# First stage of a decoder kernel: split-operand projections, a recurrence product kept in PSUM, and a new order of the slots

### What is the reference?

```python
# attention: each projection is layer-normalized
def _proj_ln(x, W, b, g, beta):
    y = jnp.einsum('blc,cd->bld', x, W) + b
    ...
    return (y - mu) * jax.lax.rsqrt(var + EPS) * g + beta
values, k, q = ...                      # _proj_ln with Wv, Wk, Wq
attn = jax.nn.softmax(jnp.einsum('blc,bLc->blL', k, q), axis=-1)
out = jnp.einsum('blL,bLc->blc', attn, values) + input_sequence
# decay recurrence over the sequence, k = v = ctx
r = 0.9 * r + k[t] * v[t]
out[t] = q[t] * r
# the two calls
x = x + attn(_layernorm(x), ...)
x = x + recurrence(_layernorm(x), ctx_1024, ctx_1024)
# then: mixture of experts, attention, cross attention, mixture of experts
```

### What does the change do?

The weights `w` and the transposed input are split into a high part, rounded to float32r, and a low part, the remainder in float32r. Each projection becomes the sum of three products, high by low, low by high, high by high. ScalarE writes the high part of the input, VectorE subtracts it from the PSUM bank at once ("in low"). The recurrence product is written back into its PSUM bank, which now comes free after the second pass. "x2 sums" and "x2 add" go behind "ln sq", "in T" and "in low" in the order. The renamed semaphores (`prod_ready` for `x2_ready` and the like) are left out of the diff.

```diff
@@ buffers
+        wh, wl = sb("wh", [P, C, 3 * D], F32R), sb("wl", [P, C, 3 * D], F32R)
-        xn, xnT, res = sbn("xn", 2, [P, T, D]), sbn("xnT", 2, [P, C, S]), sbn("res", 3, [P, T, D])
+        xn, res = sbn("xn", 2, [P, T, D]), sbn("res", 3, [P, T, D])
+        xh, xl = sbn("xh", 2, [P, C, S], F32R), sbn("xl", 2, [P, C, S], F32R)
-        prod = sbn("prod", 2, [P, T, D])
@@ order
-            "in stats", "x2 kv", "route logits", "in norm", "sco scores", "x2 sums", "x2 add", "ln sq", "in T",
+            "in stats", "x2 kv", "route logits", "in norm", "sco scores", "ln sq", "in T", "in low", "x2 sums", "x2 add",
             "x2 stats", "sco exp", "route ranks", "in qk0", "ln scale", "sco prT", "ln kT", "in qk1", "x2 norm",
             "sco inv", "sco att", "ln qT", "x2 T", "sco stats", "x2 pass", "in v")
@@ ScalarE
+            act.wait_ge(w_centred, 6)
+            s.activation(wh[:, :, :], w[:, :, :], ACT.Copy).then_inc(w_high, 1)
-                s.activation(xnT[b % 2][:, :, :], halves(bank_of("in T")), ACT.Copy).then_inc(taken("in T"), 1)
+                s.activation(xh[b % 2][:, :, :], halves(bank_of("in T")), ACT.Copy).then_inc(xT_high, 1)
@@ VectorE
+            def take_xT_low(b):
+                dve.wait_ge(xT_high, b + 1)
+                v.tensor_tensor(xl[b % 2][:, :, :], halves(bank_of("in T")), xh[b % 2][:, :, :].bitcast(F32), ALU.subtract)\
+                    .then_inc(taken("in T"), 1)
             def recur(b):
                 for t in range(T):
-                    last = v.scalar_tensor_tensor(prod[b % 2][:, t, :], x1[b % 3][:, t, :], mv3[b % 2][:, t, 0:1],
-                                                  halves(bank_of("x2 sums"))[:, t, :], ALU.subtract, ALU.mult)
-                last.then_inc(taken("x2 sums"), 1)
+                    sums = halves(bank_of("x2 sums"))[:, t, :]
+                    last = v.scalar_tensor_tensor(sums, x1[b % 3][:, t, :], mv3[b % 2][:, t, 0:1], sums, ALU.subtract, ALU.mult)
+                last.then_inc(prod_ready, 1)
             def add2(b):
                 for t in range(T):
-                    last = v.scalar_tensor_tensor(x2[b % 3][:, t, :], prod[b % 2][:, t, :], rs3[b % 2][:, t:t + 1],
+                    last = v.scalar_tensor_tensor(x2[b % 3][:, t, :], halves(bank_of("x2 sums"))[:, t, :], rs3[b % 2][:, t:t + 1],
                                                   x1[b % 3][:, t, :], ALU.mult, ALU.add)
-                last.then_inc(x2_ready, 1)
+                last.then_inc(taken("x2 sums"), 1)
-            dve.wait_ge(w_centred, 6)
+            dve.wait_ge(w_high, 1)
+            v.tensor_tensor(wl[:, :, :], w[:, :, :], wh[:, :, :].bitcast(F32), ALU.subtract).then_inc(w_split, 1)
@@ TensorE
+            def split_products(out, t, cols, b):
+                for c in range(C):
+                    for n, (x, w_) in enumerate(((xh, wl), (xl, wh), (xh, wh))):
+                        last = t_.matmul(out, x[b % 2][:, c, t * P:(t + 1) * P], w_[:, c, cols],
+                                         start=c == 0 and n == 0, stop=c == C - 1 and n == 2)
+                return last
             def project_qk(t, b):
-                for c in range(C):
-                    last = t_.matmul(bank_of(part)[:, :], xnT[b % 2][:, c, t * P:(t + 1) * P], w[:, c, 0:2 * D],
-                                     start=c == 0, stop=c == C - 1)
-                last.then_inc(full(part), 1)
+                split_products(bank_of(part)[:, :], t, slice(0, 2 * D), b).then_inc(full(part), 1)
             def project_v(b):
-                products(bank_of("in v"), xnT[b % 2], w[:, :, 2 * D:3 * D]).then_inc(full("in v"), 1)
+                for t in range(T):
+                    last = split_products(halves(bank_of("in v"))[:, t, :], t, slice(2 * D, 3 * D), b)
+                last.then_inc(full("in v"), 1)
```

More of the change, by code:

```diff
@@ L169, in phase_a @@
         var, rstd, xn_ready, res_ready = sem("var"), sem("rstd"), sem("xn_ready"), sem("res_ready")
+        w_high, w_split, xT_high = sem("w_high"), sem("w_split"), sem("xT_high")
         squares, qkv_rstd, qk_scaled, v_scaled, vn_ready = [sem(n) for n in ("squares", "qkv_rstd", "qk_scaled", "v_scaled", "vn_ready")]
@@ L172, in phase_a @@
         var3, rstd3 = sem("var3"), sem("rstd3")
-        kv_ready, x2_ready, var4, rstd4 = sem("kv_ready"), sem("x2_ready"), sem("var4"), sem("rstd4")
+        kv_ready, prod_ready, var4, rstd4 = sem("kv_ready"), sem("prod_ready"), sem("var4"), sem("rstd4")
         x2n_ready, x3_ready = sem("x2n_ready"), sem("x3_ready")
@@ L237, in store_x2 @@
             def store_x2(b):
-                sync.wait_ge(x2_ready, b + 1)
+                wait_taken(sync, "x2 sums", b)
                 sync.dma_start(x2_rows[b], x2[b % 3][:, :, :]).then_inc(x2_stored[b % 3], 16)
@@ L387, in _, with take_xT_high @@
                               allow_slow_non_contiguous=True).then_inc(columns_in, 16)
-            def take_xnT(b):
+            act.wait_ge(w_centred, 6)
+            s.activation(wh[:, :, :], w[:, :, :], ACT.Copy).then_inc(w_high, 1)
+            def take_xT_high(b):
                 wait_full(act, "in T", b)
@@ L470, in take_x2nT @@
                 s.activation(x2nT[b % 2][:, :, :], halves(bank_of("x2 T")), ACT.Copy).then_inc(taken("x2 T"), 1)
-            slots({"in T": take_xnT, "ln sq": square_qkv, "ln scale": scale_qkv,
+            slots({"in T": take_xT_high, "ln sq": square_qkv, "ln scale": scale_qkv,
                    "ln qT": partial(take_T, "ln qT", qT, gqT, bqT), "ln kT": partial(take_T, "ln kT", kT, gkT, bkT),
@@ L550, in recur @@
                 for t in range(T):
-                    last = v.scalar_tensor_tensor(prod[b % 2][:, t, :], x1[b % 3][:, t, :], mv3[b % 2][:, t, 0:1],
-                                                  halves(bank_of("x2 sums"))[:, t, :], ALU.subtract, ALU.mult)
-                last.then_inc(taken("x2 sums"), 1)
+                    sums = halves(bank_of("x2 sums"))[:, t, :]
+                    last = v.scalar_tensor_tensor(sums, x1[b % 3][:, t, :], mv3[b % 2][:, t, 0:1], sums, ALU.subtract, ALU.mult)
+                last.then_inc(prod_ready, 1)
             def add2(b):
                 dve.wait_ge(rstd3, b + 1)
-                wait_taken(dve, "x2 sums", b)
+                dve.wait_ge(prod_ready, b + 1)
                 if b >= 3:
@@ L561, in add2 @@
                 for t in range(T):
-                    last = v.scalar_tensor_tensor(x2[b % 3][:, t, :], prod[b % 2][:, t, :], rs3[b % 2][:, t:t + 1],
+                    last = v.scalar_tensor_tensor(x2[b % 3][:, t, :], halves(bank_of("x2 sums"))[:, t, :], rs3[b % 2][:, t:t + 1],
                                                   x1[b % 3][:, t, :], ALU.mult, ALU.add)
-                last.then_inc(x2_ready, 1)
+                last.then_inc(taken("x2 sums"), 1)
             def stats4(b):
-                dve.wait_ge(x2_ready, b + 1)
+                wait_taken(dve, "x2 sums", b)
                 if b >= 2:
@@ L637, in _ @@
             dve.wait_ge(consts, CONSTS)
-            dve.wait_ge(w_centred, 6)
-            slots({"in stats": stats, "in norm": norm, "in qk0": partial(take_qk, 0), "in qk1": partial(take_qk, 1),
+            dve.wait_ge(w_high, 1)
+            v.tensor_tensor(wl[:, :, :], w[:, :, :], wh[:, :, :].bitcast(F32), ALU.subtract).then_inc(w_split, 1)
+            slots({"in stats": stats, "in norm": norm, "in low": take_xT_low, "in qk0": partial(take_qk, 0), "in qk1": partial(take_qk, 1),
                    "in v": take_v, "sco scores": score_max, "sco inv": invert, "sco att": attend, "sco stats": stats3,
@@ L663, in _ @@
             pe.wait_ge(consts, CONSTS)
-            pe.wait_ge(w_centred, 6)
             pe.wait_ge(rows_in, 64)
@@ L674, in project_qk @@
                 wait_free(pe, part, b)
+                if b == 0:
+                    pe.wait_ge(w_split, 1)
                 wait_taken(pe, "in T", b)
-                for c in range(C):
-                    last = t_.matmul(bank_of(part)[:, :], xnT[b % 2][:, c, t * P:(t + 1) * P], w[:, c, 0:2 * D],
-                                     start=c == 0, stop=c == C - 1)
-                last.then_inc(full(part), 1)
+                split_products(bank_of(part)[:, :], t, slice(0, 2 * D), b).then_inc(full(part), 1)
             def project_v(b):
```

### What does the profiler show before the change?

How to read it: one execution, slowest core, us unless ns; L and a number is a source line. 1 busy time by engine, 2 the same in 40 slices (tenths; PEclk the granted TensorE clock), 3 DMA queues, 4 the chain that set the end, 5 groups by cost and what they waited for, 6 DMA issues and landing times. The chain is left out here.

```text
span 2732.5 us, 49486 instructions
## 1 busy us (share of the span) xinstructions
PE 2354.2 (86%) x16048; PEld 1842.8 (67%) x16048; DVE 1869.3 (68%) x4490; ACT 1643.3 (60%) x3283; POOL 1352.9 (50%) x1313
## 2 busy tenths in 40 slices
PE   5999999669999958999999999986999898599881
PEld 3667676559999835565665656654787777599881
DVE  3888888545656437777777777772777777477783
ACT  3777777545555426776766767663444343388883
POOL 4777777453334255455454545521556565202556
PEclk9999999779999978999999999996999999799996
DMA  2222222152222001111111111113233433355896
GB/s 62 73 67 74 70 71 66 40 168 73 86 65 66 18 29 32 42 39 43 41 41 42 38 42 39 33 39 127 86 117 121 137 124 107 128 160 181 275 279 199
DMA packets 236524, 241.65 MB, mean 88 GB/s; under 512 B 36926, under 2 KB 222528, under 8 KB 236144
## 3 DMA queue, kind: packets, MB, share of 16 engines
q1 hardware_dynamic: 214704, 192.11, 23.0%
q0 software_dynamic: 20480, 46.39, 5.3%
q10 hardware_dynamic: 1088, 0.00, 0.0%
HBM read 132.78 MB, written 101.25 MB: 86 GB/s over the span
## 5 line engine op out<-in xcount | busy, mean ns | idle before, releaser
L1554 DVE TENSOR_REDUCE f_nm<-f_raw 128x4 f32<-128x1024 f32 x256 | 312.8, 1222 | 107.5 <-PE f_raw L1667 104.6
L1390 POOL TENSOR_TENSOR f_hm<-f_hm,f_mhalf 128x64 f32<-128x64 f32 x32 | 366.4, 11449 | 2.7
L1459 ACT ACTIVATE f_PT<-f_sco 128x1024 f32<-128x1024 f32 x256 | 262.2, 1024 | 99.1 <-PE f_sco L1684 98.7
L2399 POOL DMA_INDIRECT d_pick<-expert_out,e_out_slots x128 | 133.2, 1041 | 221.7 <-DMA expert_out<-d_eo 135.7
L916 ACT ACTIVATE b_hT<-b_H,b_b1r 128x512 f32<-128x512 f32 x128 | 88.4, 691 | 162.4 <-PE b_H L1046 147.0
L1684 PE MATMUL f_sco<-f_q4T,f_k4T 64*128 64x256 f32 x1024 | 130.9, 336 | 51.0 <-DMA f_q4T<-f_nmT 36.6
L1925 POOL DMA_INDIRECT expert_in<-g_xm,e_slots x128 | 129.8, 1014 | 40.2 <-issue 37.0
L677 PE MATMUL a_bank<-a_w,a_xnT 128*128 128x512 f32 x256 | 127.1, 621 | 21.9 <-ACT a_xnT L394 21.9
L1061 PE MATMUL b_O<-b_w2l,b_hTh 128*128 128x256 f32 x512 | 145.9, 285 | 0.0
L1061 PE MATMUL b_O<-b_w2h,b_hTh 128*128 128x256 f32 x512 | 144.7, 283 | 0.0
L1061 PE MATMUL b_O<-b_w2h,b_hTl 128*128 128x256 f32 x512 | 143.6, 280 | 0.0
(11 more groups left out here) (368 smaller groups left out, 7722.3 us busy)
## 6 DMA issues: line engine op xcount, KB each, us to landing
e_xs<-expert_in SPq DMA_DIRECT2D x85, 256.0 KB, 3.3
expert_out<-d_eo SPq DMA_DIRECT2D x85, 256.0 KB, 2.5
x_scratch<-a_x SPq DMA_DIRECT2D x64, 256.0 KB, 3.1
b_w<-in_L_ffn_W_dram SPq DMA_DIRECT2D x16, 1024.0 KB, 5.7
a_x<-in_x_dram SPq DMA_DIRECT2D x32, 256.0 KB, 3.8
a_cx<-in_ctx_dram SPq DMA_DIRECT2D x32, 256.0 KB, 3.4
f_x<-x_scratch SPq DMA_DIRECT2D x32, 256.0 KB, 2.7
f_q4T<-f_nmT SPq DMA_DIRECT2D x128, 64.0 KB, 2.3
```

What stands on the lines that cost most here:

```text
L1390: g.tensor_tensor(hm[b % 2][:, :], hm[b % 2][:, :], mhalf[:, :], ALU.pow).then_inc(hroot, 1)
L1459: s.activation(PT[n % 3][:, t, :, :], heads(SCO), ACT.Exp, scale=float(DH) ** -0.5).then_inc(probs_ready, 1)
L1554: v.tensor_reduce(nm[:, t, g * HG:(g + 1) * HG], heads(RAW), AX.X, ALU.max, negate=True)\
L2399: g.indirect_dma_start(pick[b % GR][:, t, c, :], None, ex.eo_d[k], bass.IndirectOffsetOnAxis(ap=ex.out_slots[:, b, t, c:c + 1], axis=0), b ...
```

### How long did it take before?

| | before |
|---|---|
| time, median of 3 runs | 2748.13 us (2747.97 to 2748.63) |
| span of the profiled execution | 2732.5 us |
| granted TensorE clock, 60 to 500 us | 1.00 |
| VectorE's take of the value projection, two successive rounds | starts at 300.52 and 315.58 us |
| decay sums in the round between | start at 302.94 us |
| busy in 150 to 300 us: PE, PEld | 138.09, 102.17 us |
| busy in 150 to 300 us: DVE, ACT, POOL | 126.66, 117.82, 108.53 us |

### Faster or slower?

The kernel needs nearly the same time, 0.33% less.

The changed kernel takes 2738.94 us (median of 20 runs, 2731.28 to 2753.81); the kernel before took 2747.87 us in the same comparison. The ratio is 0.9967, with a 95% interval of 0.9956 to 0.9978: 6 to 12 us faster. The time lies 1 us from the predicted 2738 us and inside its range.

What follows compares the result with a forecast made beforehand. TensorE and the loop feeding it bound the first stage: 1.0 us saved, 0.7 lost, perhaps 0.1 gained, net 0.4 over 31 rounds, 12 us, less about 3 at the start: 2739, with the tail 2738 us; range 2720 to 2762.

Steps and rivals of the forecast that it cites:

- slack behind the second recurrence pass: First stage, VectorE: the pass falls from 2.68 to about 0.9 us, but what follows starts perhaps only 0.1 us earlier.
- TensorE's 1.0 us of saved passes: First-stage projections and value product: exact float32 passes of 5.2 us a round become 4.2 us, saving TensorE 1.0 us.
- The delay of 0.7 us: First stage: the low part, priced at 0.69 us between ScalarE's copy and the projections, starts these 0.7 us later each round.
- The hole ahead of the transposes: First stage, TensorE: transposes don't move, so the decay sums' old place before them becomes a hole of about 1.6 us.
- The net of 0.4 us a round: First stage: net gain of 0.4 us a round, over 31 rounds 12 us.
- the delay of 3 us at the start: Kernel start: splitting the weights delays the first round by about 3 us.
- The other side: First stage: the new hole lowers the granted clock, over 1 us in most rounds, about 2770 us; slower by over 0.2%: 0.24.

### Why was the prediction right in its sum and wrong in its path?

**The main cause.** The first stage ends 9.8 us sooner, and the kernel takes 0.9967 of its time. A steady round, the distance between two of VectorE's takes of the value product, went from 15.05 to 14.60 us. Most of this comes from keeping the recurrence product in PSUM. Done alone in the kernel before, that took the steady round to 14.77 us, 0.28 of the 0.45, and the time to 0.9981 (0.9967 to 0.9995). With the product put back to SBUF in the changed kernel, the round was 15.15 us and the time 1.0016 (0.9997 to 1.0034) of before: the whole gain was gone.

The second pass over the product, which reads two SBUF tiles when the product lies there, took 2.68 us while GpSimd added the residual, and 0.88 us with the product in PSUM beside the same adds. In the changed kernel with the product in SBUF it began later and met only the end of GpSimd's adds: its first half took about 1.02 us, its second half, behind them, 0.47. The Trainium skill, SBUF — State Buffer, section Who interferes with whom, states that a VectorE instruction with two SBUF inputs contends with a GpSimd instruction that reads SBUF, and that one with at most one SBUF input, outside the two-port performance modes, doesn't. The 2.68, 0.88 and 0.47 us agree.

Behind that pass lies a chain: statistics of x2, GpSimd's root, ScalarE's normalized x2, TensorE's transposes of it, the value product. TensorE waited for it in the kernel before, 0.26 to 0.28 us in most rounds.

**The step that failed.** The prediction said that VectorE had slack behind the second recurrence pass, so that its speed would be worth perhaps 0.1 us, and booked the gain as TensorE's 1.0 us less the low part's 0.7 us. There was no slack. The pass was sized right, at about 0.9 us, and what follows it does start only slightly earlier, 7.98 us after the take of the value product instead of 8.17; but this path, and not TensorE's work on the projections, sets the round of the changed kernel. The pass's time in PSUM was worth 0.28 us a round alone and 0.55 us with the rest of the change in place, where the pass with the product in SBUF took 1.42 us instead of 0.88.

The reason is in the kernel before: the x2 transposes start 0.71 us behind the group ahead of them, where a group without a wait takes 0.43. The idle column and the waits view hardly show this. The Trainium skill, Perfetto Trace Analysis, section Tensor Engine Instruction, states that the profiler estimates a matmul's end. Here the modelled end, 0.60 us after the start, covered most of a gap that only the starts show.

**TensorE's 1.0 us of saved passes.** By the starts of groups it was about 0.8 us: the two query-key groups last 1.47 and 1.48 us instead of 1.79 and 1.72, the value product 1.50 instead of 1.73. The old passes add up to 5.24 us, as the prediction had it (5.2); the new ones to 4.45 instead of 4.2, since the first product of a group starts 0.31 us ahead of the second (0.20 for the value product), and only the others 0.23 (0.12). Little of the 0.8 us reaches the round. Against the kernel with only the product in PSUM, the projections start 0.71 us later and the value product starts at the same place, 12.86 us after the take instead of 12.84; only the value product's own 0.2 us remains, 14.57 against 14.77. Leaving out another third of the query and key products, four at 0.23 us each, left the round at 14.56 us.

**The delay of 0.7 us** of the projections was right in size: they start 6.27 us after the take, 5.54 before. The prediction put all of it to the low part. With the split left out and the new order kept they start at 6.02 already, as the decay sums and rank products stand ahead of them on TensorE. With the split kept and the sums ahead of the transposes on TensorE alone they start at 6.27 too, behind the low part: either one alone delays them. **The hole ahead of the transposes** was right too, 1.60 us. Filling it again, with the decay sums first on TensorE alone, left the undisturbed round at 14.59 us.

**The net of 0.4 us a round** came out at 0.45, **the delay of 3 us at the start** at 3.04 (the first take at 33.55 instead of 30.51), and the time at 2738.94 us. That the sum agrees so well is luck: the PSUM product was worth 0.28 us instead of 0.1, split and order together 0.17 instead of 0.3, and the two errors nearly cancel.

**Split and order need each other.** With the product in PSUM, the split in the old order makes a round of 15.06 us at full clock, the new order without the split 14.97, both together 14.60, neither 14.77. Together they gain 0.17 us a round, some 5 us in 31 rounds, and give 4.0 us back at the start (first take at 33.55 against 29.52) and more in rounds at a lower clock. By the profiled executions the first stage ended at 535.13 us with all parts and at 533.61 us with the PSUM product alone. The intervals of the two times, 0.9956 to 0.9978 and 0.9967 to 0.9995 of before, overlap, so whether split and order bring anything on top stays open.

**The other side**, a clock that falls because of the new hole of about 1.6 us, hardly happened: with holes of 1.50 to 1.71 us the clock stayed up in 27 of 28 steady rounds, and it fell in the one round where the hole had grown to 1.98. That round took 15.95 us instead of 14.60, so the price of over 1 us was right; the granted clock from 60 to 500 us was 0.99. In the split's old order on all engines, with the hole ahead of the projections, 22 of 28 rounds were hit and the time was 1.0149 of before.

### What carries over to other kernels?

Follow each chain that crosses engines to the point where it meets TensorE again, and measure the distance between the starts of groups there: a wait of 0.3 us in every round can hide under modelled matmul ends. Here, work taken from TensorE ahead of such a meeting point gained nothing while the chain arrived later, and work taken from the chain gained until TensorE set the round. A VectorE pass over two SBUF tiles beside a busy GpSimd is worth a look even where VectorE seems to have time; one operand left in PSUM made it three times as fast here. When a sum agrees, test its terms: two errors had cancelled in this one.

### What did the runs show of the hardware?

A half of the second recurrence pass (128x256) over two SBUF tiles took 1.23 and 1.49 us in most rounds of the kernel before, beside GpSimd's residual adds, and 0.48 us in its last three rounds, which have no such add. With one operand in PSUM it took 0.48 us beside the same adds.

The longest hole of TensorE did not by itself tell how often the granted clock fell. In the changed kernel a single hole of 1.50 to 1.71 us ahead of the transposes left it at 2.4 GHz in 27 of 28 rounds, and in the round where the hole was 1.98 us it fell to half, 1.2 GHz. Two of its variants, with the product in SBUF and with fewer query and key products, had one such round each, with holes of 2.02 and 1.93 us. With the new order and exact float32 projections the longest hole was 1.90 us, and no steady round had a fall. With the decay sums moved into that hole on TensorE alone, the holes of a round were at most 0.55 and 1.40 us, with only four transposes and the small rank products between them, and the clock fell in 12 of 28 rounds. With mostly 0.20 and 2.22 us it fell in 22. A round with a fall was 0.8 to 1.9 us longer than the others of its kernel, as the products after it started 0.43 instead of 0.23 us apart. Why it fell in some of these rounds and not in others stays open.
